# Input statistics, mask matmuls and the order of products in a gated attention kernel

## The edit

Three things change. The inverse standard deviation of the input was found on VectorE (a bit trick and three Newton steps, eleven operations per half of the input); now ScalarE takes logarithm and exponential and GpSimd makes one Newton step, and the second half's variance and the keeping of sequence 1 come a step later in VectorE's order. The mask is written by four 64-row matmuls into quarters of the array instead of two of 128 rows. In the product phase four output units are followed by two units of k, where two were followed by one.

```diff
-RSQRT_STEPS = 11
-
-
-def rsqrt(nc, dve, y, x, work, stepped, before):
-
-    steps = [lambda: nc.vector.tensor_scalar(work.bitcast(I32), x.bitcast(I32), 1, -1,
-                                             ALU.logical_shift_right, ALU.bitwise_xor),
-             lambda: nc.vector.tensor_scalar(y.bitcast(I32), work.bitcast(I32), RSQRT_GUESS, None, ALU.add)]
-    for _ in range(3):
-        steps += [lambda: nc.vector.scalar_tensor_tensor(out=work, in0=y, scalar=-0.5, in1=y,
-                                                         op0=ALU.mult, op1=ALU.mult),
-                  lambda: nc.vector.tensor_tensor(work, work, x, ALU.mult),
-                  lambda: nc.vector.scalar_tensor_tensor(out=y, in0=work, scalar=1.5, in1=y,
-                                                         op0=ALU.add, op1=ALU.mult)]
-    for k, step in enumerate(steps):
-        step().then_inc(stepped, 1)
-        dve.wait_ge(stepped, before + k + 1)
...
-        mask_f = sb("mask_f", [P, 3, 2, WIN])
-        mask_h = sb("mask_h", [P, 3, 2 * WIN], BF16)
+        mask_f = sb("mask_f", [P, 2, 2, 2, WIN])
+        mask_h = sb("mask_h", [P, 2, 2, 2 * WIN], BF16)
...
-            for b in range(2):
-                rows = rows_at(b)
-                for odd in range(2):
-                    own, prev = side(odd, b), 1 - side(odd, b)
-                    for kind in ((1 + odd, 0) if odd == 0 else (1 + odd,)):
-                        nc.gpsimd.affine_select(out=mask_f[rows, kind, own, :], in_=mask_f[rows, kind, own, :],
-                                                compare_op=ALU.is_ge, fill=MASKED, base=0, pattern=[[-1, WIN]],
-                                                channel_multiplier=1).then_inc(consts, 1)
-                    nc.gpsimd.affine_select(out=mask_f[rows, 1 + odd, prev, :], in_=mask_f[rows, 1 + odd, prev, :],
+            for r in range(2):
+                rows = rows_at(r)
+                for own in range(2):
+                    nc.gpsimd.affine_select(out=mask_f[rows, :, own, own, :], in_=mask_f[rows, :, own, own, :],
+                                            compare_op=ALU.is_ge, fill=MASKED, base=0, pattern=[[0, 2], [-1, WIN]],
+                                            channel_multiplier=1).then_inc(consts, 1)
+                    nc.gpsimd.affine_select(out=mask_f[rows, 0, own, 1 - own, :], in_=mask_f[rows, 0, own, 1 - own, :],
                                             compare_op=ALU.is_ge, fill=MASKED, base=0, pattern=[[1, WIN]],
                                             channel_multiplier=-1).then_inc(consts, 1)
-                nc.gpsimd.memset(mask_f[rows, 0, 1 - b, :], MASKED).then_inc(consts, 1)
+                    nc.gpsimd.memset(mask_f[rows, 1, own, 1 - own, :], MASKED).then_inc(consts, 1)
...
             def refine(y, x, work, seeded, stepped, n):
 
                 pool.wait_ge(seeded, n + 1)
@@ -458,6 +404,46 @@
                 nc.gpsimd.tensor_tensor(y, work, y, ALU.mult).then_inc(stepped, 1)
                 pool.wait_ge(stepped, nth(n, NEWTON, 3))
 
+            def refine_input(h):
+
+                chunks = slice(h * HC, (h + 1) * HC)
+                refine(stat[:, 0, chunks], stat[:, 3, chunks], stat[:, 1, chunks], input_seeded, input_newton, h)
+
+            refine_input(0)
+            nc.gpsimd.memset(ffn[:, :, :, :], 0.0).then_inc(consts, 1)
+            pool.wait_ge(consts, 25)
+            nc.gpsimd.memset(ffn[:, NF - 1, :, 1:SEQ + 1], 1.0).then_inc(consts, 1)
...
+                if s == -LEAD + 2:
+                    refine_input(1)
...
+            def seed_input(h):
+
+                chunks = slice(h * HC, (h + 1) * HC)
+                act.wait_ge(stat_step, nth(h, 4, 3))
+                nc.scalar.activation(stat[:, 2, chunks], stat[:, 3, chunks], ACT.Ln).then_inc(input_log, 1)
+                act.wait_ge(input_log, h + 1)
+                nc.scalar.activation(stat[:, 0, chunks], stat[:, 2, chunks], ACT.Exp, scale=-0.5).then_inc(input_seeded, 1)
+
             square_input(0)
+            seed_input(0)
             keep_input(0)
             square_input(1)
...
+                if s == -LEAD + 1:
+                    seed_input(1)
...
-            def invert_deviation(h):
-                chunks = slice(h * HC, (h + 1) * HC)
-                dve.wait_ge(stat_step, nth(h, 4, 3))
-                rsqrt(nc, dve, stat[:, 0, chunks], stat[:, 3, chunks], stat[:, 1, chunks], rsqrt_step, h * RSQRT_STEPS)
-
             def scale_input(h):
                 chunks = slice(h * HC, (h + 1) * HC)
+                dve.wait_ge(input_newton, nth(h, NEWTON, 3))
                 nc.vector.tensor_tensor(xc[:, chunks, :], xc[:, chunks, :], per_token(0, chunks), ALU.mult) \
                     .then_inc(xn_ready, 1)
...
             variance_of_input(0)
-            invert_deviation(0)
             scale_input(0)
...
+                if s == -LEAD + 1:
+                    variance_of_input(1)
+                if s == -LEAD + 2:
+                    keep_normalised(1)
...
                 if s == -LEAD:
                     keep_normalised(0)
-                    variance_of_input(1)
-                if s == -LEAD + 1:
-                    keep_normalised(1)
-                if s == -LEAD + 2:
-                    invert_deviation(1)
...
-                hidden_keys = mask_h[:, 1 + n % 2 if w else 0, :].unsqueeze(1).broadcast_to([P, FH // 2, 2 * WIN])
                 for r in range(2):
-                    nc.tensor.matmul(psum[:, S_BANK + r, :].rearrange("p (i k) -> p i k", k=2 * WIN), ident_h[:, :],
-                                     hidden_keys, start=True, stop=False)
+                    for b in range(2):
+                        rows = rows_at(r)
+                        hidden_keys = mask_h[rows, int(w == 0), side(n, b), :].unsqueeze(1)
+                        nc.tensor.matmul(psum[rows_at(b), S_BANK + r, :].rearrange("p (i k) -> p i k", k=2 * WIN),
+                                         ident_h[rows, rows], hidden_keys.broadcast_to([HALF, FH // 2, 2 * WIN]),
+                                         start=True, stop=False)
...
-    for n in range(NG):
-        UNITS_OF_TURN += [("out", 2 * n), ("out", 2 * n + 1), ("k", n)]
+    for n in range(0, NG, 2):
+        UNITS_OF_TURN += [("out", g) for g in range(2 * n, 2 * n + 4)] + [("k", n), ("k", n + 1)]
...
-                for n in range(NG):
+                for n in range(0, NG, 2):
                     if t:
-                        pair_products(2 * n, t)
-                        pair_products(2 * n + 1, t)
+                        for g in range(2 * n, 2 * n + 4):
+                            pair_products(g, t)
                     if t < TURNS:
                         project_k(n, t)
+                        project_k(n + 1, t)
```

More of the change, by code:

```diff
@@ L33 @@
 MASKED = -1e20
-RSQRT_GUESS = 0x5F3759DF + 1
 CT = 64
@@ L252, in gate_branch @@
         ident_zero, ident_ready = sem("ident_zero"), sem("ident_ready")
-        stat_step, rsqrt_step = sem("stat_step"), sem("input_rsqrt_step")
+        stat_step = sem("stat_step")
+        input_log, input_seeded, input_newton = sem("input_log"), sem("input_seeded"), sem("input_newton")
         centred, squared, xn_ready = sem("centred"), sem("squared"), sem("xn_ready")
@@ L385, in _ @@
             pool.wait_ge(ident_ready, 1)
-            nc.gpsimd.memset(mask_f[:, :, :, :], 0.0).then_inc(consts, 1)
+            nc.gpsimd.memset(mask_f[:, :, :, :, :], 0.0).then_inc(consts, 1)
             pool.wait_ge(consts, 1)
-            for b in range(2):
-                rows = rows_at(b)
-                for odd in range(2):
-                    own, prev = side(odd, b), 1 - side(odd, b)
-                    for kind in ((1 + odd, 0) if odd == 0 else (1 + odd,)):
-                        nc.gpsimd.affine_select(out=mask_f[rows, kind, own, :], in_=mask_f[rows, kind, own, :],
-                                                compare_op=ALU.is_ge, fill=MASKED, base=0, pattern=[[-1, WIN]],
-                                                channel_multiplier=1).then_inc(consts, 1)
-                    nc.gpsimd.affine_select(out=mask_f[rows, 1 + odd, prev, :], in_=mask_f[rows, 1 + odd, prev, :],
+            for r in range(2):
[5 more added lines that the diff above has]
+                    nc.gpsimd.affine_select(out=mask_f[rows, 0, own, 1 - own, :], in_=mask_f[rows, 0, own, 1 - own, :],
                                             compare_op=ALU.is_ge, fill=MASKED, base=0, pattern=[[1, WIN]],
                                             channel_multiplier=-1).then_inc(consts, 1)
-                nc.gpsimd.memset(mask_f[rows, 0, 1 - b, :], MASKED).then_inc(consts, 1)
+                    nc.gpsimd.memset(mask_f[rows, 1, own, 1 - own, :], MASKED).then_inc(consts, 1)
             pool.wait_ge(consts, 13)
-            nc.gpsimd.tensor_copy(mask_h[:, :, :].rearrange("p n (t k) -> p n t k", k=WIN), mask_f[:, :, :, :]).then_inc(consts, 1)
```

(16 more changed lines are left out.)

## The computation

```python
xn = _layernorm(x, axis=-1)                      # (x - mean) / sqrt(var + 1e-5)
# s: linear branch, per token
q = relu(xn @ Wq).reshape(b, s, 64, 64) * SCALE
k = relu(xn @ Wk).reshape(b, s, 64, 64)
v = (xn @ Wv).reshape(b, s, 64, 64)
kv = einsum('bsid,bsjd->bsdj', k, v)
out = einsum('bsid,bsdj->bsij', q, kv)
out = out / (einsum('bsid,bsd->bsi', q, k.sum(axis=2))[..., None] + 1e-6)
s = out.reshape(b, s, 4096) @ Wo + bo
# g: in each of 2 layers, windows of 64 tokens that see themselves and the window before
sim = einsum('bhwid,bhwjd->bhwij', bq, bk)
mask = (i < j) | (i > j + WINDOW) | (j == -1)
attn = softmax(where(mask, -max, sim))
x = x + s * silu(g)
```

## Where the time went without the edit

| | |
|---|---|
| time, median of 3 runs | 913.23 us (913.13 to 914.83) |
| profiled execution | 913.36 us, its span 911.5 us |
| busy TensorE / VectorE / ScalarE / GpSimd | 91% / 73% / 59% / 43% |
| TensorE busy from 33 to 430 us (gate branch) | 356.2 of 397 us |
| TensorE busy from 430 us on (linear branch) | 457.9 of 481.5 us |
| product matmul L1577, 64x64 on 64x65, float32 | 4096, mean 221 ns, median 218 ns |
| k matmul L1548, 128x128 on 128x256, float16 | 768, mean 273 ns |
| mask matmul L970, 128x128 on 128x512, bf16 | 64, median 379 ns |

### Its profile

One profiled execution on the slowest core, in us unless ns is written; L12 is line 12 of the kernel. 1 busy time (PEld: TensorE's weight loads), 2 busy tenths in 40 slices (PEclk: granted clock), 3 DMA queues, 4 the chain that ended last, 5 costly groups with the idle time before them and its releaser, 6 DMA issues.

```text
span 911.5 us, 37478 instructions
## 1 busy us (share of the span) xinstructions
PE 825.7 (91%) x16904; PEld 609.7 (67%) x16904; DVE 663.9 (73%) x1234; ACT 536.5 (59%) x1263; POOL 391.4 (43%) x472
## 2 busy tenths in 40 slices
PE   2677889999989999987889999999999999999986
PEld 1344545555555555553578888889888898888974
DVE  6778778888878888863558486684866848578487
ACT  1457668676778888873472634536355363553635
POOL 6556645656556666630043417053170521706110
PEclk9889989999999999999999999999999999999999
DMA  7005200000000000000250000000000000000000
GB/s 236 2 1 203 100 1 16 15 21 24 13 1 1 1 2 1 1 1 1 68 129 4 4 4 16 4 15 4 6 13 4 15 4 10 10 4 16 4 15 9
DMA packets 14512, 22.80 MB, mean 25 GB/s; under 512 B 3684, under 2 KB 11664, under 8 KB 13840
## 3 DMA queue, kind: packets, MB, share of 16 engines
q1 hardware_dynamic: 14352, 20.40, 7.3%
HBM read 19.34 MB, written 1.05 MB: 22 GB/s over the span
## 4 chain that ended last, share of the span: by engine, by line
PE 45%; DVE 2%; DMA 1%; SPq 1%; issue 1%; ACT 1%; ACTq 0%; DVEq 0%
PE psum L1539 19%; PE psum L1593 9%; PE psum L1548 9%; PE psum L1577 7%; DMA o_s<-in_L_attn_Wo 1%; DVE v_s L1445 1%; SPq L1306 1%; PE psum L1563 1%; DVE o_s L1470 0%; ACT wo_sb L1382 0%; DVE recip L1459 0%; ACT q_s L1360 0%; ACT denom L1367 0%; ACT y_sb L1375 0%; DVE y_sb L1296 0%
## 5 line engine op out<-in xcount | busy, mean ns | idle before, releaser
L1539 PE MATMUL psum<-xn_t,lin_w 128*64 128x128 f16 x6144 | 189.5, 220 | 2.9 <-ACT q_s L1360 1.4
L1539 PEld LDWEIGHTS psum<-xn_t,lin_w 128*64 128x64 f16 x6144 | 174.9, 110 | 17.3 <-issue 15.0
L1327 POOL TENSOR_TENSOR k_acc<-k_acc,v_s 128x1024 f32<-128x1024 f32 x49 | 115.8, 2364 | 35.7 <-ACT v_s L1354 31.7
L1395 ACT ACTIVATE lin_w<-o_s 128x256 f16<-128x256 f32 x256 | 89.6, 411 | 66.5 <-PE psum L1593 65.1
L1481 DVE TENSOR_TENSOR lin_w<-o_s,lin_w 128x256 f16<-128x256 f32 x256 | 92.9, 418 | 41.0 <-ACT lin_w L1395 41.0
L542 ACT ACTIVATE prob<-psum,negmax,rn 128x128 f32<-128x128 f32 x256 | 113.1, 464 | 4.1 <-POOL negmax L426 2.7
L1292 POOL TENSOR_TENSOR y_sb<-y_sb,y_low 128x256 f32<-128x256 f32 x7 | 5.1, 728 | 231.3 <-ACT y_low L1375 231.3
L1593 PE MATMUL psum<-wo_sb,lin_w 64*128 64x256 f16 (+1 forms) x2048 | 99.4, 243 | 2.7 <-DVE lin_w L1481 2.7
L1548 PE MATMUL psum<-xn_t,lin_w 128*128 128x256 f16 x768 | 93.7, 273 | 1.0 <-PEq L174 1.0
L1354 ACT ACTIVATE v_s<-psum 128x1024 f32<-128x1024 f32 x49 | 50.2, 1024 | 73.1 <-PE psum L1548 73.1
L1445 DVE TENSOR_TENSOR v_s<-psum,k_sum 128x1024 f32<-128x1024 f32 x64 | 78.3, 1224 | 19.8 <-PE psum L1539 19.0
(11 more groups left out here) (164 smaller groups left out, 1367.4 us busy)
## 6 DMA issues: line engine op xcount, KB each, us to landing
o_s<-in_L_attn_Wo SPq DMA_DIRECT2D x16, 256.0 KB, 7.2
lin_w<-in_L_attn_Wq SPq DMA_DIRECT2D x1, 2048.0 KB, 7.7
lin_w<-in_L_attn_Wk SPq DMA_DIRECT2D x1, 2048.0 KB, 13.2
lin_w<-in_L_attn_Wv SPq DMA_DIRECT2D x1, 2048.0 KB, 17.6
lin_w<-in_L_attn_Wo SPq DMA_DIRECT2D x4, 512.0 KB, 3.6
wqkv_sb<-in_L_ffn_wqkv SPq DMA_DIRECT2D x2, 768.0 KB, 5.7
lin_w<-in_L_attn_x SPq DMA_DIRECT2D x2, 512.0 KB, 6.2
lin_w<-rotary SPq DMA_DIRECT2D x1, 1024.0 KB, 7.7
```

Source lines behind the costliest of these rows:

```text
L1327: nc.gpsimd.tensor_tensor(k_acc[:, :, :], k_acc[:, :, :], k_parts[n], ALU.add).then_inc(k_added, 1)
L1395: nc.scalar.activation(o_half(c, piece, HIGH), o_piece(piece), ACT.Copy).then_inc(o_high, 1)
L1539: last = nc.tensor.matmul(by_head(kind, g)[h * HALF:(h + 1) * HALF, n, :], weight(WEIGHT[kind], i, a), xn_t[:, b, t, h, :], start=(k == 0) ...
```

## Forecast, written ahead of the run

The prediction took TensorE to bound the linear branch's product phase and the mask to hold TensorE before the gate branch's scores; 6.4 + 5.4 + 1.9 - 0.5 = 13.2 us saved gave 900 us, range 894 to 907.

## Timing with the edit

Faster: a run takes 1.4% less time than it did.

The changed kernel takes 900.09 us (median of 4 runs, 898.37 to 905.4) where the kernel before took 913.37 (median of 4). The ratio of the mean times is 0.9861, 95% interval 0.9825 to 0.9897; by this ratio the change gains 12.7 us. The forecast was 900, range 894 to 907. The profiled execution took 898.37 us, its span 896.6.

A forecast was written before the change was run, and what follows sets the result against it.

The forecast's parts named there:

- three terms: Gains summed over the kernel: input statistics 1.9 us, gate-branch mask 5.4, product-phase order 6.4 less 0.5 for the last turn.
- 0.9 us for the first half of the input: Kernel start: two ScalarE and four GpSimd operations take about 2.1 us instead of VectorE's 10.65 to 13.62, saving 0.9.
- about 1 more leaves VectorE's prologue in the second half: Gate branch's prologue, second half of the input: about 1 us more saved on VectorE, within the 1.9 us term.
- I count 20 tiles, 5.4 us: Gate branch: quarter mask matmuls save 0.27 us in each of 32 tiles; not all kept, 20 tiles counted, 5.4 us.
- The 18 waits: Gate branch: VectorE waited for scores at 18 of the 26 middle tiles, so not all of the mask's saving is kept.
- 0.23 us by the prediction: Linear branch's product phase: about 0.23 us a cycle lost at two changes of matmul shape; 28 x 0.23 = 6.4 us saved.
- may cost half a microsecond: Last turn of the product phase: two slots are reused sooner, which may cost 0.5 us.

The follow-up runs named there:

- run 141: Not a follow-up run: in "the counts run 141, 128, 128, 115" the word is a verb, and 141 is a count of product matmuls.

## Review

### Why the time was right and its parts were not

The total of 900 us came out (900.09 measured), but by luck: it was the sum of three terms that were each off, one too small and two too large. Each part put alone on the kernel before measured, by the ratio of the times: the input statistics 7.1 us less (ratio 0.9922), the mask in quarters 3.4 less (0.9963), the new order of products 2.5 less (0.9973). Their product, 0.9859, agrees with the whole change's 0.9861, so the parts add up, within intervals of 1.7 to 2.7 us each way. The prediction had 1.9, 5.4 and 5.9 (6.4 less 0.5 for the last turn).

**The main cause is the shorter prologue of the gate branch**: the new way of the input statistics, put alone on the kernel before, gives 7.1 us by the ratio, where the whole change gives 12.7. The prediction sized it at 0.9 us for the first half of the input, and that was nearly right: the scaling starts at 12.56 us instead of 13.62. The step that failed is the next one, "about 1 more leaves VectorE's prologue in the second half", for which no row was read. Where nothing disturbs them, these small operations take 0.17 us each. In the second half of the kernel before the eleven held VectorE from 43.87 to 48.80 us, and the second tile's keys stood in the queue behind them, for which TensorE waited 5.60 us. One integer operation on 128x8 elements took 2.27 us, and another 0.82. GpSimd was at work on tensor operations just then, and the long operation ended with GpSimd's, at 47.00 and 46.96 us:

```profile
42.63 2.04 POOL L435 TENSOR_TENSOR prob<-prob,rinv 128x512 f32<-128x512 f32 x2 [0.93 <-DVE rinv L756]
44.62 2.34 POOL L446 TENSOR_TENSOR rot_third<-rot_third,qk_sin 128x1024 f32<-128x1024 f32 x1
44.73 2.27 DVE L70 TENSOR_SCALAR stat<-stat 128x8 int32<-128x8 int32 x1
```

Three more traces of kernels that keep these operations (with the mask alone, with the new order alone, with the units of k cut in two) have the same operation at 2.27 us, each time ending within 0.03 us of GpSimd's.

The Trainium skill, "SBUF — State Buffer", SBUF: two separate sides, says that VectorE, in its two-port modes, and GpSimd share a pair of ports that one instruction holds until it ends, while the other engine blocks; these rows agree, and so does the first half, where the first of the two integer operations took 0.94 us and ended at 11.59 beside a GpSimd fill that ended at 11.56. No run here took GpSimd's operation away, so the lock is read from the times, not shown by an experiment.

With the statistics alone changed, VectorE starts on the third tile's keys 5.8 us earlier, at 54.10 us instead of 59.90. With the second half's statistics alone it starts 2.8 us earlier and the kernel takes 2.0 us less (ratio 0.9978). The other 3.0 us appear only when the first half is changed too. About 1.1 of them are its own shorter chain. The rest lies in rows of the first tile that are longer in the run with the second half alone: twelve small matmuls take 2.44 us there, against 1.36, and eight transposes 1.95, against 1.09. No wait and no lower granted clock stands beside them (1.00 from 30 to 34 us), so why they are longer stays open.

**TensorE's clock** took part, and was no term of the prediction. With the statistics alone the steps from the third tile on equal those of before to 0.03 us, except where the clock differs: tiles 7 and 8 take 26.1 us instead of 28.7. Before, the clock was granted at 0.57 of 2.4 GHz on average from 112 to 120 us and 0.88 from 120 to 128, which is the 1.2 GHz level for 8.8 us of these (2 x 8 x 0.55). With the statistics alone it was granted at 0.79 from 104 to 112 us and then in full up to 128, which is the lower level for 3.4 us. TensorE had been busy for 5.8 of the 8 us before the fall. The program of these tiles is the same, so only their place in time and what went ahead differ. Over the whole span the mean granted clock was 0.981 before, and 0.983 both with the statistics alone and in the changed kernel. So of the 14.9 us between the two profiled spans the clock accounts, as an estimate, for about 2 (0.019 x 911.5 less 0.017 x 896.6); it moves time between stages more than it changes the sum.

In the changed kernel what the clock gave at one end went at the other, there together with a longer pause. Between the last tile's keys and the linear branch it takes 3.7 us less. In the first turn it takes 3.6 more: the clock was granted at 0.79 from 432 to 440 us and at 0.57 from 452 to 460, and TensorE paused for 3.33 us up to 453.73, where the longest pause of that turn was 1.31 before. The two pauses, before and after, which the profile puts down to no engine:

```profile
464.03 2.09 PE L1539 MATMUL psum<-xn_t,lin_w 128*64 128x128 f16 x68 [1.31 <-issue]
```

```profile
453.73 0.43 PE L1535 MATMUL psum<-xn_t,lin_w 128*64 128x128 f16 x4 [3.33 <-issue]
```

The changed kernel's four runs spread over 7 us; 19 runs of the kernel before spread over 6. The Trainium skill, "TensorE: Matmul & The Clock Gate", Terms, puts the cost of a throttled stretch at the throttled time times the part of the pulses that is missing, here one half; between the last tile's keys and the linear branch that would be an estimate of 3.4 us for the 6.7 us at the lower level before (2 x 14 x 0.24), and the trace agrees with its 3.7.

**The mask** was right in its mechanism: four quarters run side by side, and the scores begin 0.24 us after the mask, where it was 0.52. Wrong was the step "I count 20 tiles, 5.4 us"; with the mask alone the kernel took 3.4 us less. VectorE's waits for scores were read as if the time went straight to the end. (The 18 waits stood in a stretch of 30 tiles, not of the 26 that the prediction names.) With the mask alone, only 0.09 us a tile was kept of the 0.28 in eleven steps at the same clock, 1.0 of 125.3 us. What one step gains is in large part handed back in the next, as waits for ScalarE's exponentials and in the layer norm behind them (7.0 us of waits for exponentials in the changed kernel between 60 and 420 us, 3.8 before).

**The order of products** was right in its mechanism and its size in the middle turns: a change between quarter-array and whole-array matmuls and back costs 0.23 us by the prediction, 0.22 by the turn that lost four pairs of them (55.19 us, 56.07 before), and 0.26 by a run with 8 more pairs a turn (58.18 us, 14.5 us slower in all). The Trainium skill, "TensorEngine Tiling (Array Packing)", Key Properties, says that changing the tiling mode drains TensorE; the trace agrees with these numbers. The two kinds of matmul differ in type as well, and no run separates the two.

The step that failed is the last turn, "may cost half a microsecond". The products of that turn took 15.94 us instead of 14.55, 1.4 more, with three waits of 1.3 to 1.7 us for slots two places back; the new order alone on the kernel before has the same waits and 15.9 us. Giving that turn four slots in rotation took these waits away but did not bring the time back (15.9 us, kernel 901.69 us): TensorE then paused for 1.2 to 1.6 us with no engine to wait for. The last section has what it waited for. Pauses of this kind had no term in the prediction. With the new order alone three of them, 1.54, 0.57 and 0.33 us, fell into the turns ahead, and the seven turns took 389.8 us instead of 392.7, only 2.9 less where 7 x 0.88 = 6.2 would have been due.

The last stretch of the changed kernel, from its last products to the end, is 2.8 us longer in the two profiles. Half of that is not the order's. The output projection behind the products ran at a granted clock of 0.72 for 6 us (878 to 884), and from the last division to the end the kernel took 18.2 us, 16.9 before. The traces of the six other kernels, with either order, took 18.1 to 18.4 us there, also with such a dip of the clock behind their products; the trace of before alone had the full clock.

### What to carry to other kernels

Price an operation that leaves an engine by its rows at the very place, not by a sister's rows: the same eleven operations took 3.0 us in one place and 4.9 in another, beside a busy neighbour engine, and a queue stood behind them. A wait that gets shorter is a gain only where the next wait does not grow; look for the engine that ends second. Group matmuls of one array shape, at a quarter of a microsecond for each change and its return, and check the turn in which one of the groups is missing. Compare several traces before a difference in one stretch is put down to the change: the clock moved single stretches by 1.4 to 3.7 us here.

### What had not been expected

A shift of a tile by a few us changed the time of later tiles by up to 2.7 us, although nothing was changed in them: the only difference that the profile shows there is TensorE's granted clock.

Some of TensorE's pauses are waits for its own instructions. With rotating slots in the last turn, its pauses came after every 128 product matmuls (the counts run 141, 128, 128, 115), 3.75 and 4.02 us apart. With their weight loads that is 256 instructions. The Trainium skill, "Runtime: NRT & Kernel Launch", Instruction fetch mechanics, says that an engine's instructions come in blocks of 256. The trace agrees: the profile's page has a queue of kind instruction with 133 packets of 16 KB in all, for some 34,000 recorded instructions of TensorE, one packet to 256 of them:

```profile
q8 instruction: 133, 2.18, 1.0%
```

In these three pauses a packet of this queue landed at 868.08, 871.90 and 875.91 us, and TensorE went on at 869.50, 873.25 and 877.27. The same holds in all eight traces. Their linear branches have 24 pauses of more than 0.25 us that the profile puts down to no engine. Counted in recorded matmuls and weight loads, every one of them stands at the same place of a block of 256 (remainder 193 or 194), and every one ends 1.2 to 1.7 us after a packet has landed. The pause of 3.33 us in the changed kernel's first turn is one of these, at a time when the DMA engines were fully busy (share 1.00 from 444 to 452 us). No run changed how instructions arrive, so this is read from the times and the counts.
